# Reordered set-up of a recurrent block: weight maxima, low parts, projection tiles and demodulation in other places

**Profiler page.** The page is one execution under the profiler, slowest core; times in us unless marked ns, Lnnn a source line. Parts: engine busy times, 40 slices in busy tenths (PEclk is TensorE's granted clock), DMA queues, the critical chain, the costliest instruction groups (busy, mean ns, idle before and its releaser), DMA issues.

```text
span 2005.4 us, 57738 instructions
## 1 busy us (share of the span) xinstructions
PE 1984.4 (99%) x25248; PEld 1646.8 (82%) x25248; DVE 1254.5 (63%) x2229; ACT 568.9 (28%) x1120; POOL 454.5 (23%) x454
## 2 busy tenths in 40 slices
PE   8999999999999999999999999999999999999999
PEld 8878878788887878878788787887878888787898
DVE  5777666475764757556565565756647576575665
ACT  3234133141321413223131231413214132131324
POOL 0113204032040321303123040320403204032142
PEclk9999999999999999999999999999999999999999
DMA  7222724345253452524436244362434525345332
GB/s 297 107 101 70 262 66 148 117 133 185 64 163 102 138 169 76 173 94 145 148 96 187 77 138 137 116 191 63 153 111 133 185 64 167 99 141 186 107 111 81
DMA packets 82727, 265.69 MB, mean 132 GB/s; under 512 B 9298, under 2 KB 10450, under 8 KB 80083
## 3 DMA queue, kind: packets, MB, share of 16 engines
q1 hardware_dynamic: 82514, 262.32, 40.8%
HBM read 232.93 MB, written 29.36 MB: 131 GB/s over the span
## 4 chain that ended last, share of the span: by engine, by line
PE 92%; DVE 6%; issue 1%; ACT 1%; DMA 0%; SPq 0%; DVEq 0%; ACTq 0%
PE ps L393 23%; PE ps L395 22%; PE ps L394 21%; PE ps_c L400 9%; PE ps_r L400 9%; PE ps_z L400 8%; DVE hist L1328 1%; DVE work L1325 1%; PE ps_last L400 0%; DVE work L1297 0%; DVE yy L1412 0%; PE ps_z L719 0%; DVE raw L1400 0%; DVE home L1474 0%; DMA stage_ab<-raw_c_z 0%
## 5 line engine op out<-in xcount | busy, mean ns | idle before, releaser
L393 PE MATMUL ps<-x_parts,home 128*128 128x512 f32 (+1 forms) x1088 | 421.7, 388 | 1.2 <-DVE home L1474 1.2
L395 PE MATMUL ps<-x_parts,home 128*128 128x512 f32 (+1 forms) x1088 | 412.0, 379 | 0.0
L394 PE MATMUL ps<-x_parts,home 128*128 128x512 f32 (+1 forms) x1088 | 410.8, 378 | 0.0
L1217 POOL TENSOR_TENSOR work<-work 128x256 f32<-128x256 f32 x127 | 103.0, 811 | 1279.6 <-ACT work L814 1279.6
L814 ACT ACTIVATE work<-work 128x256 f32<-128x256 f32 x254 | 106.0, 417 | 729.3 <-DVE work L1297 729.3
L395 PEld LDWEIGHTS ps<-x_parts,home 128*128 128x128 f32 x1088 | 205.6, 189 | 39.3
L393 PEld LDWEIGHTS ps<-x_parts,home 128*128 128x128 f32 x1088 | 206.1, 189 | 35.7 <-DVE home L1474 1.7
L394 PEld LDWEIGHTS ps<-x_parts,home 128*128 128x128 f32 x1088 | 206.3, 190 | 35.1
L400 PEld LDWEIGHTS ps_r<-hist,w_u_r 128*128 128x128 f16 x6096 | 185.0, 98 | 38.1 <-issue 29.1
L400 PEld LDWEIGHTS ps_c<-rh_parts,w_u_h 128*128 128x128 f16 x6096 | 186.4, 98 | 31.5 <-issue 27.2
L393 PE MATMUL ps<-a_parts,home 128*128 128x512 f32 (+1 forms) x512 | 204.0, 398 | 0.4 <-DVE yy L1683 0.3
(11 more groups left out here) (142 smaller groups left out, 3014.5 us busy)
## 6 DMA issues: line engine op xcount, KB each, us to landing
home<-kept_cond SPq DMA_DIRECT2D x60, 512.0 KB, 4.5
home<-kept_key SPq DMA_DIRECT2D x60, 512.0 KB, 4.7
home<-kept_gate SPq DMA_DIRECT2D x60, 512.0 KB, 3.9
home<-kept_value SPq DMA_DIRECT2D x60, 512.0 KB, 3.8
home<-kept_w_r SPq DMA_DIRECT2D x56, 512.0 KB, 4.2
home<-kept_w_z SPq DMA_DIRECT2D x56, 512.0 KB, 3.9
raw<-x SPq DMA_DIRECT2D x64, 256.0 KB, 4.3
x<-x SPq DMA_DIRECT2D x60, 256.0 KB, 5.6
```

Source lines behind the costliest of these rows:

```text
L393: pe.matmul(ps_tile, w(0, k, m), data[:, 0, k], start=first, stop=False, **group)
L394: pe.matmul(ps_tile, w(0, k, m), data[:, 1, k], start=False, stop=False, **group)
L395: return pe.matmul(ps_tile, w(1, k, m), data[:, 0, k], start=False, stop=last, **group)
L1217: pool.tensor_tensor(kept, zg, state, ALU.mult).then_inc(zh_done, 1)
```

**Old kernel.**

- median of three runs: 2009.02 us (2006.19 to 2009.37)
- profiled execution: 2007.2 us, span 2005.4 us
- TensorE matmul busy: 1984.4 us (99%)
- TensorE weight load busy: 1646.8 us (82%)
- VectorE busy: 1254.5 us (63%)
- ScalarE busy: 568.9 us (28%)
- GpSimd busy: 454.5 us (23%)
- granted TensorE clock, mean: 0.998

**Task.**

```
for t in range(128):                                  # a gated recurrence over 128 steps, batch 64, width 512
    z  = sigmoid(x[:, t] @ W_z + h @ U_z + vz)        # vz = video @ C_z + b_z, and so on
    r  = sigmoid(x[:, t] @ W_r + h @ U_r + vr)
    hh = tanh(x[:, t] @ W + (r * h) @ U + vh)
    h  = (1 - z) * h + z * hh
x = x + block_cumsum(h @ W_attn.T + bias)             # cumsum over the 512 outputs
d = rsqrt((ys * ys) @ (weight * weight) + 1e-8)       # demodulation, ys = cond / sqrt(512)
y = ((x * ys) @ weight) * d
xr, xk = mix of y and y one step earlier
x = x + sigmoid(xr @ W_r.T) * (relu(xk @ W_k.T) ** 2 @ W_v.T)
```

**Patch.** Only the set-up stage and the demodulation's place are touched; the arithmetic is the same.

- The maximum of each 16-bit weight is taken on VectorE ahead of projection tiles that were taken before it, and TensorE's `top` for `u_r`, `u_z` and `u_h` stands in other places.
- On TensorE one projection tile stands behind each recurrent product from step 1 on; in steps 3 to 5 the tiles of window 1's reset projection are put in whole.
- The four scans of the attention weight come earlier (steps 2 and 3), its maximum in step 4, and its two halves are written in two pieces each (`rows_in`).
- The demodulation vector is finished on VectorE in step 5's place (after the state of step 4) and no longer in the first window; its square root moves behind the gates of step 4 on ScalarE.
- `reset_gate(0, 1)` goes ahead of the last high half, and the low part of `cond` is written in two pairs.

```diff
@@ -212,7 +212,12 @@
 
         def pieces(name):
 
-            return 1 if name in W16 else KT
+            return 2 if name == "attn" else 1 if name in W16 else KT
+
+        def rows_in(name, i):
+
+            each = KT // pieces(name)
+            return slice(i * each, (i + 1) * each)
 
         def split_count(name, k):
 
@@ -724,6 +729,7 @@
 
                 i = W16.index(name)
                 pe.wait_ge(max_done, i + 1)
+                wait(pe, scale_done, 2 * i)
                 pe.matmul(ps_cols[:, 0, i:i + 1], share[:, :], wmax[:, i:i + 1], start=True, stop=True)\
                     .then_inc(top_done, 1)
 
@@ -738,37 +744,38 @@
             first_half("zproj", "w_z", (0, 1))
             condition("c_h", ps_c)
             first_half("hproj", "w_h", (2, 3))
+            top("u_r")
             condition("c_r", ps_r)
             weights_split(pe, "w_r")
             pe.wait_ge(bias_col, 1)
             pe.wait_ge(taken["zproj"], 1)
             half_pair("rproj", "w_r", 0, 0, 0)
-            top("u_r")
+            top("u_z")
             pe.wait_ge(taken["zproj"], 2)
             half_pair("rproj", "w_r", 0, 1, 1)
-            pe.wait_ge(taken["hproj"], 1)
-            half_pair("rproj", "w_r", 1, 0, 2)
-            top("u_z")
             pe.wait_ge(cgate_taken, len(WC))
             weights_split(pe, "u_r")
             reset_product(0, 1)
+            top("u_h")
+            pe.wait_ge(taken["hproj"], 1)
+            half_pair("rproj", "w_r", 1, 0, 2)
             pe.wait_ge(taken["hproj"], 2)
             half_pair("rproj", "w_r", 1, 1, 3)
-            top("u_h")
             weights_split(pe, "u_z")
             update_product(0, 1)
             pe.wait_ge(taken["rproj"], 1)
             half_pair("zproj", "w_z", 1, 0, 0)
+            weights_split(pe, "u_h")
+            candidate(0, 1)
             pe.wait_ge(taken["rproj"], 2)
             half_pair("zproj", "w_z", 1, 1, 1)
-            weights_split(pe, "u_h")
-            candidate(0, 1)
+            reset_update(0, 2)
             pe.wait_ge(taken["rproj"], 3)
             half_pair("hproj", "w_h", 1, 0, 2)
-            reset_update(0, 2)
+            candidate(0, 2)
             pe.wait_ge(taken["rproj"], 4)
             half_pair("hproj", "w_h", 1, 1, 3)
-            candidate(0, 2)
+            reset_update(0, 3)
             pe.wait_ge(sq_done, 1)
             pe.wait_ge(ysq_done, 2)
             for m in range(KT):
@@ -776,19 +783,15 @@
                     mm = pe.matmul(ps_small[:, m], cond_sq[:, k, m * P:(m + 1) * P], ysq[:, k],
                                    start=k == 0, stop=k == KT - 1)
             mm.then_inc(demod_acc, 1)
-            reset_update(0, 3)
-            next_reset(0, front)
             candidate(0, 3)
-            next_reset(0, back)
-            next_reset(1, front)
+            next_reset(0, every)
             reset_update(0, 4)
-            next_reset(1, back)
+            top("attn")
+            next_reset(1, every)
             candidate(0, 4)
             next_reset(2, every)
             reset_update(0, 5)
             next_reset(3, front)
-            pe.wait_ge(scale_done, 6)
-            top("attn")
             candidate(0, 5)
             next_reset(3, back)
             next_update(0, front)
@@ -885,7 +888,9 @@
                 w = staged(act, name)
                 i = W16.index(name)
                 act.wait_ge(scale_done, 2 * i + 1)
-                act.mul(wt[name][:, 0], w, wscale[:, i:i + 1]).then_inc(w_hi, 1)
+                for j in range(pieces(name)):
+                    ks = rows_in(name, j)
+                    act.mul(wt[name][:, 0, ks], w[:, ks], wscale[:, i:i + 1]).then_inc(w_hi, 1)
 
             def hi_weight(name, ks=range(KT)):
                 for k in ks:
@@ -1146,13 +1151,13 @@
             act.wait_ge(taken["zproj"], 2)
             act.activation(zg, at_step(zproj, 0), ACT.Sigmoid).then_inc(z_sig, 1)
             hi_weight("w_r")
+            hi_scaled("u_r")
             act.wait_ge(taken["hproj"], 2)
             act.activation(hc, at_step(hproj, 0), ACT.Tanh).then_inc(c_tanh, 1)
             condition("c_r", ps_r, B_R)
-            hi_scaled("u_r")
             hi_scaled("u_z")
+            reset_gate(0, 1)
             hi_scaled("u_h")
-            reset_gate(0, 1)
             update_gate(0, 1)
             tanh(0, 1)
             reset_gate(0, 2)
@@ -1166,20 +1171,21 @@
             reset_gate(0, 3)
             update_gate(0, 3)
             tanh(0, 3)
-            act.wait_ge(demod_acc, 1)
-            act.activation(demod[:, :, :], ps_small, ACT.Sqrt, bias=eps[:, :]).then_inc(root_done, 1)
             reset_gate(0, 4)
             update_gate(0, 4)
+            act.wait_ge(demod_acc, 1)
+            act.wait_ge(scale_done, 2 * len(W16) - 1)
+            act.activation(demod[:, :, :], ps_small, ACT.Sqrt, bias=eps[:, :]).then_inc(root_done, 1)
             tanh(0, 4)
+            hi_scaled("attn")
             reset_gate(0, 5)
             update_gate(0, 5)
             tanh(0, 5)
-            hi_scaled("attn")
-            reset_gate(0, 6)
-            update_gate(0, 6)
             act.wait_ge(acc["rproj"], tiles(1, KT - 1))
             act.wait_ge(split_stored["w_r"], 16)
             hi_weight("cond")
+            reset_gate(0, 6)
+            update_gate(0, 6)
             tanh(0, 6)
             reset_gate(0, 7)
             act.wait_ge(taken["rproj"], tiles(1, KT - 1))
@@ -1456,16 +1462,17 @@
                 dve.tensor_scalar(unscale[:, i:i + 1], wpow[:, i:i + 1], 1.0 / (WEIGHT_TOP * STATE_SCALE), None,
                                   ALU.mult).then_inc(scale_done, 1)
 
-            def lo_scaled(name):
+            def lo_scaled(name, js=(0,)):
                 w = staged(dve, name)
-                dve.wait_ge(w_hi, split_count(name, 0))
                 i = W16.index(name)
-                w_split = wt[name]
                 dve.wait_ge(scale_done, 2 * i + 2)
-                dve.scalar_tensor_tensor(w_split[:, 1].rearrange("p k m -> p (k m)"),
-                                         w.rearrange("p k m -> p (k m)"), wscale[:, i:i + 1],
-                                         w_split[:, 0].rearrange("p k m -> p (k m)"), ALU.mult, ALU.subtract)\
-                    .then_inc(w_lo, 1)
+                for j in js:
+                    ks = rows_in(name, j)
+                    dve.wait_ge(w_hi, split_count(name, j))
+                    dve.scalar_tensor_tensor(wt[name][:, 1, ks].rearrange("p k m -> p (k m)"),
+                                             w[:, ks].rearrange("p k m -> p (k m)"), wscale[:, i:i + 1],
+                                             wt[name][:, 0, ks].rearrange("p k m -> p (k m)"), ALU.mult, ALU.subtract)\
+                        .then_inc(w_lo, 1)
 
             def lo_weight(name, ks=range(KT)):
                 for k in ks:
@@ -1484,8 +1491,6 @@
                     dve.wait_ge(z_moved, 1)
                 dve.wait_ge(taken["zproj"], tiles(g, KT - 1))
                 update(g, 0)
-                if first:
-                    demodulation()
                 style(q, 0)
                 style(q, 1)
                 lo_xs(q, 0)
@@ -1767,12 +1772,13 @@
             take_half("zproj", 0, 0, zproj, "c_z", 0)
             take_half("zproj", 0, 1, zproj, "c_z", 1)
             lo_weight("w_h")
+            lo_weight("w_r")
+            largest("u_r")
             dve.wait_ge(cgate_taken, WC.index("c_h") + 1)
             take_half("hproj", 0, 0, hproj, "c_h", 2)
+            scale("u_r")
             take_half("hproj", 0, 1, hproj, "c_h", 3)
-            lo_weight("w_r")
-            largest("u_r")
-            scale("u_r")
+            largest("u_z")
             dve.wait_ge(z_sig, 1)
             dve.wait_ge(c_tanh, 1)
             dve.tensor_tensor(hc, hc, zg, ALU.mult).then_inc(zc_done, 1)
@@ -1780,30 +1786,29 @@
             dve.tensor_scalar(at_step(hist[:, 0], 0), hc, STATE_SCALE, None, ALU.mult).then_inc(h_hi, 1)
             dve.tensor_scalar(state, hc, STATE_SCALE, None, ALU.mult).then_inc(state_done, 1)
             state_low(0, 1)
-            largest("u_z")
             lo_scaled("u_r")
             dve.wait_ge(cgate_taken, WC.index("c_r") + 1)
             take_half("rproj", 0, 0, rproj, "c_r", 0)
-            take_half("rproj", 0, 1, rproj, "c_r", 1)
             scale("u_z")
             largest("u_h")
-            take_half("rproj", 1, 0, rproj, "c_r", 2)
+            take_half("rproj", 0, 1, rproj, "c_r", 1)
+            dve.wait_ge(taken["rproj"], 2)
+            reset_pre(0, 1)
+            scale("u_h")
             lo_scaled("u_z")
-            scale("u_h")
-            dve.wait_ge(taken["rproj"], 2)
-            reset(0, 1)
+            reset_state(0, 1)
             lo_scaled("u_h")
             dve.wait_ge(taken["zproj"], 2)
             update(0, 1)
+            take_half("rproj", 1, 0, rproj, "c_r", 2)
             take_half("rproj", 1, 1, rproj, "c_r", 3)
```

(38 more changed lines are left out.)

**After the run.** The kernel needs nearly the same time, 0.25% less.

The changed kernel takes 2003.56 us (median of 7 executions, 2000.91 to 2005.54), the kernel before 2009.02 us (7 executions, 2006.19 to 2010.28). The ratio is 0.9975 with a 95% interval of 0.9966 to 0.9984: 5.5 us less.

What follows compares the result with a forecast made beforehand. TensorE was taken to bound the kernel (matmuls busy 99% of the span), so only set-up idle time and slow clock could be won. 6.9 + 3.6 = 10.5 us, less 3.5 us of new waits: 2009 - 7 = 2002 us, between 1998 and 2006.5.

Steps and rivals of the forecast that it cites:

- What could come back at most: 10.5 us: Set-up: 6.9 us of TensorE's waits plus 3.6 us of slow clock behind the two long ones.
- 3.6 us by the clock: Set-up, behind the two long waits: clock 0.91 over 20 us each, costing 1.8 us each.
- 6.9 of the 8.0 us: Set-up waits: 3.0 us attention maximum, 2.3 us u_z's low half, 0.8 us first reset product, 0.8 us a state.
- New waits of 3.5 us: Set-up: some 0.7 us each for u_r's and u_h's maxima, 1.5 us for the demodulation, 0.6 us for later steps.
- u_r's maximum, u_h's maximum: Set-up: it now stands close in front of TensorE's use, a new wait of some 0.7 us.
- For the demodulation 1.5 us: Ahead of step 5's reset: 3.7 us on VectorE, partly covered by the update product and half a tile; 1.5 us left.
- The demodulation saves nothing by leaving the first window: First window: no gain from taking the demodulation out, since VectorE had slack there.
- The net of 7 us: Whole kernel: 10.5 us won less 3.5 us of new waits, from 2009 to 2002 us.
- the case on the other side: Set-up: three new waits of about 2.3 us, each slowing the clock, 12.3 us against 10.5 gained: 2011 us; slower 0.05.

Runs made afterwards that it cites:

- first trace: The changed kernel, nothing altered, in its first profiled execution: 2001.15 us, 97.99 us between the marks, with the clock held.
- third trace: The changed kernel, nothing altered, profiled a third time: 97.99 us between the marks, with the clock held.

**Why the prediction was right, and where its sum was not complete.**

**The main cause.** TensorE bounds this kernel, and the set-up made it wait twice for VectorE, 3.0 us for the attention maximum and 2.3 us for the low half of u_z, with a stretch at half clock behind each. The change takes both away. Between two marks of the set-up (the start of the product for c_h and the start of window 1's first reset product) the profiled execution became 7.1 us shorter: TensorE's idle time fell from 8.03 to 3.56 us, and its busy time for the same matmuls from 97.05 to 94.43 us, because the clock held. Moving the attention maximum alone brought 3.7 us between the marks, and 2005.16 against 2008.28 us. The early part alone (maxima, low parts and projection tiles of the recurrent weights) brought 1.3 us in a trace where TensorE's clock fell behind a new wait; such a fall costs 3.1 us between two traces of the changed kernel, so where the clock holds the early part would be worth about 4.4 us, an estimate from these two numbers. In the median of the executions the whole change brought 5.5 us.

**What could come back at most: 10.5 us, of it 3.6 us by the clock.** Right in kind. The changed kernel's first trace has a clock of 1.00 in both stretches that had 0.91 before, and TensorE's waits in the set-up fell from 8.0 us (3.0, 2.3, three of 0.8 and one of 0.3) to 3.4 us. The prediction counted 6.9 of the 8.0 us, and its 3.6 us for the clock were too many: TensorE's busy time fell by 2.6 us.

**New waits of 3.5 us.** Right in sum, 3.4 us, and only partly in its items. For u_r's maximum 0.7 us were forecast and 0.8 came. For u_h's maximum 0.7 us were forecast and none came. For the demodulation 1.5 us were forecast; it left 1.2 us at once and most of the 1.0 us at the next state. With the demodulation put back into the first window both went, and the set-up was 2.3 us shorter in the trace: that part of the change loses time. In the medians that kernel took 2001.13 against 2003.07 us, with intervals that overlap.

**The demodulation saves nothing by leaving the first window.** Right: with it back there, that window's only wait of TensorE was the 1.2 us that it has in every version.

**The net of 7 us.** It met the 7.1 us between the marks, in part by luck: 1.1 us of waits that were not counted and 1.0 us too much for the clock cancel. The time itself is a second piece of luck. The sum was read from an execution of 2007.2 us and taken from the median of 2009.02 us. From trace to trace the time fell by 6.05 us, since 1.05 us went ahead of the first mark. The medians, 5.5 us apart, mix executions with more and with fewer falls of the clock, in the kernel before too: of its 35 executions run beside the experiments, 12 had a mean clock of 0.999 (median 2007.07 us), 9 had 0.998 (2008.09 us) and 14 had 0.997 (2009.80 us). Of the changed kernel's 21 executions 12 had 1.000 (2001.95 us) and 9 had 0.998 (2004.49 us). The highest groups are 5.1 us apart and the lowest 5.3 us. So the changed kernel's falls alone do not explain why 5.5 us came and not 7.

**The step that was incomplete.** The sum took the new waits at their own length and left a fall of the clock to the case on the other side, where three waits grow to 2.3 us each and the time is 2011 us. No wait grew so far; the longest new one is 1.2 us. But 0.8 us was enough for a fall: in the trace of the changed kernel that has one, the clock fell right behind the wait for u_r's maximum, for 6.8 us at half speed, and 9 of 21 executions have the lower mean clock that goes with it. With both maxima taken in the middle of other work neither was waited for, no execution of six had the lower clock, and the kernel took 2001.29 us, against 2002.87 us of the changed kernel beside it. That makes the wait the likely cause of the fall: by chance the nine falls would miss these six executions in 6.3% of cases. The intervals of the two times overlap.

**What stays open.** The early part at 4.4 us (estimated), the attention maximum at 3.7 us and the demodulation at -2.3 us add up to 5.8 us, 1.3 us less than the 7.1 us of the whole. The rest may be the whole reset tiles and the attention halves written in pieces, which no run has alone. And no trace shows an execution of the kernel before at a mean clock of 0.999 or 0.997, so where its clock falls less often or more often than in the one trace is not known.

**What to carry to other kernels.**

A wait of the bounding TensorE costs its own length and, where the granted clock falls behind it, as much again or more: here 0.8 us cost 3.1 us on top in some executions. So look at the granted clock in short stretches behind each wait, and at the mean clock of several executions: groups of times that differ in it can point to a wait that is worth hiding, and a single trace may not show it. Do so for the kernel before as well. A gain that is read from one trace belongs to that execution's time (here 2007.2 us) and not to the median (2009.02 us).

When work of a helper engine is moved to fill idle time, look at what stands right behind it in that engine's program order. The demodulation added no wait of TensorE where VectorE had slack, and 2.3 us where a step's reset had to wait for it.

**What the runs showed of the hardware.**

The same 0.8 us wait for u_r's maximum was followed by 6.8 us at half clock in two traces and by none in three. In these five traces TensorE's matmuls of 128x256 first came at their full pace (one each 0.12 us, against 0.21 before) at 16.6 and 17.4 us where the clock later fell, and at 18.7, 19.1 and 19.8 us where it held. Five traces are too few to call that a rule, and the trace with the wait hidden, whose clock held, does not separate the two readings: its full pace came at 17.7 us, between the two groups. In these first stretches the record of the granted clock says 1.00 although the matmuls come at the slower pace (in the changed kernel's third trace from 14 to 19 us, with 0.21 us for a matmul up to 18.5 us), so the start has to be read from the starts of the matmuls. The kernel before reached the full pace at 16.4 us and the first trace of the changed kernel at 19.1 us, which accounts for about 1 us (an estimate from the two paces): the 1.05 us which the change seems to lose ahead of the c_h product. The Trainium skill, "TensorE: Matmul & The Clock Gate", Part 1 on the clock gate, says that the number of slow matmuls at the start of the same kernel varies from run to run; the three traces of the changed kernel agree, with 17.4, 18.7 and 19.1 us.

A wait need not be long: the clock fell behind 3.0, 2.3 and 0.8 us of idle time. Nor does every such wait bring it down. It held behind the pair of 1.2 and 1.0 us at 96 to 104 us in all three traces of the changed kernel, and behind 0.8 us at 43 us and at 115 us in the one trace of the kernel before.
